# Letting TensorE sum half the transition columns of a chunked delta-rule recurrence

## Chip, cores and metric

One NeuronCore of a Trainium2 chip runs the whole program. The metric is the device time of one execution in microseconds; for the kernel before it is the median of three runs. One further execution was profiled, and the rows below are from it.

## The reference, cut to what matters

The program is a stack of two transformer layers with adaptive layer norm (attention and a mixture of experts in each). The change lies in the attention of the second layer, which is a gated delta rule:

```
def step(S, inp):                       # S: (batch, head, 8, 16)
    q_t, k_t, v_t, g_t, b_t = inp
    S = S * jnp.exp(g_t)[..., None, None]
    mem = jnp.einsum('bhk,bhkv->bhv', k_t, S)
    delta = (v_t - mem) * b_t[..., None]
    S = S + jnp.einsum('bhk,bhv->bhkv', k_t, delta)
    o_t = jnp.einsum('bhk,bhkv->bhv', q_t, S)
    return (S, o_t)
_, o = jax.lax.scan(step, S0, (qt, kt, vt, gt, bt))
```

There are 2 batches of 512 tokens, 16 heads, keys of DK = 8 and values of DV = 16 numbers.

## The kernel before

The recurrence is cut into chunks of C = 8 tokens, NB = 64 chunks a head. For every chunk the kernel forms a transition matrix M (8 x 8), an offset N (8 x 16), and, for each of its 8 tokens t, a query row that acts on the state at the start of the chunk and an output row that does not depend on the state. What is then sequential is a scan of 63 steps, S(n+1) = M S(n) + N. 128 partitions hold 32 pairs of head and batch times 4 groups of chunks (NCG = 4), CC = 16 chunks in each.

All engines follow an order that is written out by hand; semaphores tie them together. These are the stages around the change, in each engine's own order:

- **VectorE.** For each key column k it forms an offset product (`offset_product`, L2250, 128x2048), whose sum over 8 terms TensorE makes, and a transition product (`products`, L2250, 128x1024), whose sum over 8 terms VectorE makes itself, in a tree of three additions (`pair_sum` at L2259 twice, `last_sum` at L2262). After the columns 0 and 1 it forms the 8 query products (L2290), then does columns 2 to 7. It adds the decay on the diagonal of M (L2304, semaphore `m_done`), forms the output products of tokens 0 to 5 (L360; `O_OWN` = 6) and starts the scan: per step two multiplications (L2324, they read M from PSUM) and two reductions (L2331). Every eighth step waits for one more spread of M (`m_spread`), every fourth for one more slot of offsets (`n_slot`).
- **TensorE.** It sums the offset products (L1536, 8 matmuls with the identity per column), then the query products (L1543, L1545; t + 2 matmuls for token t, banks 0 and 1), spreads M over the partitions for steps 0 to 7 and 8 to 15 (`spread_m`, L1558, banks 6 and 7), waits for the copies of the queries (`qp_in`), sums the output products t = 0 to 6 (`o_sum`, L1528, t + 1 matmuls of 128x256 each, banks 0 to 3), spreads steps 16 to 23, sums output 7, and then sums the state products of unit 0 (L1589), spreads steps 24 to 31, sums unit 1, and so on in turn. A gather (L1575) stands behind units 2 and 4. A unit is 8 chunks.
- **ScalarE.** It copies the offset sums out of PSUM (L1051), then the two halves of the query rows (L1055, semaphore `qp_in`), then fills slots of offsets for the scan (`n_slot`, L1066) between copies of state sums (L1073).
- **SyncE.** It sends the offsets to DRAM and back (L647, L650), then the query rows once both copies are there (L653), and reads them back for each group of partitions (L643, `qB_first` and `qB_rest`, 8 transfers each).
- **GpSimd.** From the first scan step on it forms output products 6 and 7 (L360); for the last one it waits for a number of `n_sum` that stands for TensorE's output sum 3. Then it forms the state products of one unit after another (L367), the first one after `qB_first`, each after the scan has passed its chunks.

Of the kernel before, what the change touches and what calls it, by code (L numbers as in the profile page):

```python
# [26 lines left out]
ACT = mybir.ActivationFunctionType  # L27
# [18 lines left out]
DK, DV = 8, 16  # L46
# [20 lines left out]
C = 8  # L67
# [4 lines left out]
CT = S // NCG  # L72
CC = CT // C
# [6 lines left out]
XR = DV + DK  # L80
# [55 lines left out]
def program(nc, a, out):  # L136
    with ExitStack() as ctx:
# [3 lines left out]
        s = Sems(lambda name: ctx.enter_context(nc.semaphore(name)))  # L141
        psum = ctx.enter_context(nc.psum_tensor("psum", [P, 8, 512], F32))
        bank = [psum[:, i, :] for i in range(8)]
# [4 lines left out]
        arena = sb("arena", [P, ARENA])  # L148
# [6 lines left out]
        ident = sb("ident", [P, P])  # L155
# [77 lines left out]
        def in_parts(name, shape):  # L233
# [35 lines left out]
        mprod = [arena[:, 3 * DV * CT + n * DK * CT:3 * DV * CT + (n + 1) * DK * CT]  # L269
                 .rearrange("p (j x c) -> p j x c", j=C, x=DK) for n in range(2)]  # L270
        assert 3 * DV * CT + 2 * DK * CT <= end
        Nsb = arena[:, end:end + DV * CT]
        Msb = v2[:, 0:CC * DK * DK]
        Nscan = arena[:, end + 4 * CT * DK + 2 * CT:][:, 0:DV * CT]
# [98 lines left out]
        O_OWN = C - 2  # L373
# [315 lines left out]
        def _(pool):  # L689
            ch = Chain(pool, s["pool"])  # L690
# [61 lines left out]
            for i in range(1, C):  # L752
                ins = pool.tensor_tensor(pair_row(Di, i)[:, 0:i, :], pair_row(Di, i - 1),
                                         dec3[:, i, :].unsqueeze(1).broadcast_to((P, i, CC)), ALU.mult)
# [1 line left out]
                    ch.link(ins)  # L756
            ins.then_inc(s["decays"], 1)

            pool.wait_ge(s["x_prod"], 2 * C + O_OWN)
            pool.wait_ge(s["scan_lo"], 1)  # L760
            for t in range(O_OWN, C):
                if t == C - 1:
                    pool.wait_ge(s["n_sum"], DK + 3)
                o_product(pool, t).then_inc(s["x_prod"], 1)
            pool.wait_ge(s["x_prod"], 3 * C)

            pool.wait_ge(s["qB_first"], 16 * VG * 2)
            for u, (n0, count) in enumerate(UNITS[:SUMMED + 1]):
# [6 lines left out]
                for v in range(VV if u < SUMMED else VV // 2):  # L775
                    ins = state_product(pool, u, v) if u < SUMMED else last_product(pool, 0, v)
# [39 lines left out]
        def _(act):  # L816
# [165 lines left out]
            for n in range(2 * CONV):  # L982
                w = CONVW + 2 * CONV + n
                ins = act.activation(taps[:, n, :], ident[:, :], ACT.Identity, scale=cols[:, w:w + 1])
# [67 lines left out]
                               n_bank(k).rearrange("p (g v c) -> p g v c", g=VG, v=VV), ACT.Copy).then_inc(s["n_in"], 1)  # L1052
            for x in range(2):
                act.wait_ge(s["n_sum"], DK + x + 1)
                act.activation(Qp.rearrange("p (x c t) -> p t x c", x=DK, c=CC)[:, 4 * x:4 * x + 4],  # L1055
                               bank[x].rearrange("p (t x c) -> p t x c", t=4, x=DK), ACT.Copy)\
                   .then_inc(s["qp_in"], 1)

            def n_slot(q):

                if q == 0:
                    act.wait_ge(s["n_to"], 16 * VG)
                if q >= 2:
                    act.wait_ge(s["scan_lo"], 8 * (q - 1))
                    act.wait_ge(s["scan_hi"], 8 * (q - 1))
                act.activation(pa[:, q % 2, :, :, :, DK].rearrange("p n v k -> p (n v k)"),  # L1066
                               Nscan[:, q * 4 * VV * DK:(q + 1) * 4 * VV * DK], ACT.Copy).then_inc(s["n_slot"], 1)

            def state_out(u):
# [4 lines left out]
                               unit_of(bank[4 + u % 2], u).rearrange("p (v c t) -> p v c t", v=VV, t=C),  # L1074
                               ACT.Copy).then_inc(s["state_out"], 1)

            n_slot(0)
            n_slot(1)
            for q in range(2, NB // 4):
                n_slot(q)  # L1080
                if q % 2 and q >= 5:
                    state_out((q - 5) // 2)
# [72 lines left out]
        def _(pe):  # L1155
# [48 lines left out]
            for b in range(B):  # L1204
                normed(0, b)
                for k in range(KD):
                    ins = pe.matmul(bank[4 + b][:, :], wdown[:, k, :], hT[:, k, half(b)],
                                    start=(k == 0), stop=(k == KD - 1))
                ins.then_inc(s["lat"], 1)

            for pair in range(2):
                for b in range(B):
                    pe.wait_ge(s["lat_in"], b + 1)
                    for t in (pair, 2 + pair):
                        pe.matmul(bank[4 * b + t][:, :], wup[:, t, :], lat[:, half(b)],
                                  start=True, stop=True).then_inc(s["up"], 1)
# [5 lines left out]
            for n in range(MODC):  # L1222
                layer, lo = (0, 2 * D + 512 * n) if n < 2 else (1, 512 * (n - 2))
                for k in range(KD):
                    ins = pe.matmul(bank[1 + n // 4 * 2][n % 4 * Q:n % 4 * Q + B, :], ccol[:, layer * KD + k, :],
                                    wmod[layer][:, k, lo:lo + 512], start=(k == 0), stop=(k == KD - 1))
# [3 lines left out]
            for m in range(NT // 2):  # L1230
                for x in range(2):
                    ins = pe.matmul(bank[2 * m][:, x * D:(x + 1) * D], lat[:, tile(2 * m + x)], wv,
                                    start=True, stop=True)
# [4 lines left out]
            for x in range(2):  # L1238
                for n in range(4):
                    ins = pe.transpose(bank[5 + 2 * x][:, tile(n)], mod_rows[:, x, tile(n)], ident[:, :])  # L1240
# [213 lines left out]
            for m in range(16):  # L1454
                ins = pe.matmul(bank[4 + m // 4][:, tile(m % 4)], mod[:, 1, GA + m // B, m % B:m % B + 1].broadcast_to((P, P)), ident[:, :],
                                start=True, stop=True)
# [66 lines left out]
            pe.wait_ge(s["ld_sel"], 64)  # L1523

            def o_sum(t):
                pe.wait_ge(s["x_prod"], 2 * C + t + 1)
                for j in range(t + 1):
                    ins = pe.matmul(bank[t // 2][:, t % 2 * 256:(t % 2 + 1) * 256], ident[:, :],  # L1528
                                    o_prod(t)[:, j].rearrange("p x c -> p (x c)"),
                                    start=(j == 0 and t % 2 == 0), stop=False, skip_group_check=True)  # L1530
                return ins
# [5 lines left out]
                                    start=(j == 0), stop=(j == C - 1), skip_group_check=True)  # L1537
                ins.then_inc(s["n_sum"], 1)

            for t in range(C):  # L1540
                pe.wait_ge(s["x_prod"], DK + t + 1)
                to = bank[t // 4][:, t % 4 * CT:(t % 4 + 1) * CT]
                pe.matmul(to, ident[:, :], qa[:, t * CT:(t + 1) * CT], start=True, stop=False, skip_group_check=True)  # L1543
                for j in range(t + 1):
                    ins = pe.matmul(to, ident[:, :], q_prod(t)[:, j].rearrange("p x c -> p (x c)"), start=False,  # L1545
                                    stop=(j == t), skip_group_check=True)
                if t % 4 == 3:
                    ins.then_inc(s["n_sum"], 1)

            def spread_m(h):  # L1550

                if h == 0:
                    pe.wait_ge(s["m_done"], 1)
                    pe.wait_ge(s["n_in"], DK)
                if h >= 2:
                    pe.wait_ge(s["scan_lo"], 2 * 8 * (h - 1))
                    pe.wait_ge(s["scan_hi"], 2 * 8 * (h - 1))
                pe.matmul(bank[6 + h % 2][:, :], selg[:, h // 2, :], Msb[:, h % 2 * 512:(h % 2 + 1) * 512],  # L1558
                          start=True, stop=True).then_inc(s["m_spread"], 1)

            spread_m(0)
            spread_m(1)
            pe.wait_ge(s["qp_in"], 2)
            for t in range(O_OWN):
                ins = o_sum(t)
# [203 lines left out]
        def _(dve):  # L1769
# [479 lines left out]
            def product(to, k, lo, hi):  # L2249
                return dve.tensor_tensor(to, Xt[:, :, lo:hi, :],  # L2250
                                         Ru[:, C + k].unsqueeze(2).broadcast_to((P, C, hi - lo, CC)), ALU.mult)
# [9 lines left out]
            def last_sum(k):  # L2261
                return ch.mark(dve.tensor_tensor(M3[:, k], mprod[k % 2][:, 0], mprod[k % 2][:, 1], ALU.add))  # L2262
# [29 lines left out]
                                  ALU.mult).then_inc(s["x_prod"], 1)  # L2292
            ch.need(quartered)
            state["ended"][1] = last_sum(1)
            for k in range(2, DK):
                products(k)
                if k > 2:
                    ch.need(quartered)
                    state["ended"][(k - 1) % 2] = last_sum(k - 1)
                quartered = tree(k)  # L2300
            ch.need(quartered)
            ch.need(last_sum(DK - 1))
            diag = Msb.rearrange("p (c e) -> p c e", c=CC)[:, :, 0:DK * DK:DK + 1]
            dve.tensor_tensor(diag, diag, by_step(A0)[:, C - 1, :].unsqueeze(2)  # L2304
                              .broadcast_to((P, CC, DK)), ALU.add).then_inc(s["m_done"], 1)
# [406 lines left out]
```

## Time and profile before

| | |
|---|---|
| median of three runs | 811.95 us (810.09 to 814.3) |
| profiled execution | 814.66 us, span 812.9 us |
| TensorE matmuls busy | 754.6 us, 93% of the span |
| VectorE busy | 535.0 us, 66% |
| ScalarE busy | 268.1 us, 33% |
| GpSimd busy | 218.5 us, 27% |
| granted TensorE clock, mean | 0.977 |

Times in the rows are microseconds from the start of the span. The part that the change touches lies between 494 and 567 us. A matmul of float32 shows as two records. In the timeline a row is a run of equal instructions: its start, the time from the start of the first to the end of the last, the engine, line and operation, the tile written and read, the shape and the number of records. A bracket tells how long the engine had been idle ahead of it and what released it.

### The profile page before, as it was taken

Reading aid. Unit: us, or ns where it says so; the run is one execution under the profiler, and the core shown is the slowest. Engines: PE = TensorE matmul, PEld = TensorE weight load, DVE = VectorE, ACT = ScalarE, POOL = GpSimd, SP = SyncE. Lnnn points to the kernel's source line nnn. Section 1 sums busy time; section 2 is a strip of 40 time slices with the busy share of each in tenths; the row PEclk is TensorE's granted clock in tenths of the full one; section 3 lists DMA queues with packets and bytes.
Section 4 is the critical chain, followed back from the end, with each engine's and each line's share of the span. In section 5 each row is a group of like instructions: output and inputs, shape, how many; then the busy total and the mean of one; then the engine's idle time right before and its main releaser. Section 6 shows DMA issues by size and latency. Waiting matters only on the chain. (4 is left out here: it accounts for less than half of the span.)

```text
span 812.9 us, 11547 instructions
## 1 busy us (share of the span) xinstructions
PE 754.6 (93%) x4010; PEld 555.8 (68%) x4019; DVE 535.0 (66%) x1323; ACT 268.1 (33%) x424; POOL 218.5 (27%) x188
## 2 busy tenths in 40 slices
PE   5988999999999999999999499999987999999995
PEld 4422332467788888887545388777863999999995
DVE  4797997268555555554799989999677453343345
ACT  2465677544334343433573212021341100000000
POOL 4542000022223232321012000577102344444321
PEclk9999999989999999999999899999998999999997
DMA  8595000100111111131031503400005999999972
GB/s 299 153 208 107 2 3 2 44 35 20 45 53 42 55 41 56 40 114 61 3 115 52 220 0 100 134 1 1 1 28 184 349 347 337 341 352 343 338 260 86
DMA packets 39333, 101.04 MB, mean 124 GB/s; under 512 B 5374, under 2 KB 19894, under 8 KB 38326
## 3 DMA queue, kind: packets, MB, share of 16 engines
q1 hardware_dynamic: 35334, 91.06, 34.7%
q0 software_dynamic: 3504, 8.98, 2.9%
q8 instruction: 27, 0.44, 0.2%
q10 hardware_dynamic: 448, 0.39, 0.2%
q14 instruction: 20, 0.16, 0.1%
HBM read 84.17 MB, written 16.44 MB: 124 GB/s over the span
## 5 line engine op out<-in xcount | busy, mean ns | idle before, releaser
L1381 PE MATMUL psum<-xr,wr 128*128 128x512 f32 x600 | 146.8, 396 | 1.0 <-DVE arena L2043 1.0
L1381 PEld LDWEIGHTS psum<-xr,wr 128*128 128x128 f32 x600 | 114.6, 191 | 25.6 <-issue 1.7
L735 POOL TENSOR_TENSOR wr<-ring,wr 128x512 fp32r<-128x512 f32 (+1 forms) x50 | 55.0, 1118 | 240.0 <-ACT wr L918 147.5
L1703 PEld LDWEIGHTS psum<-arena 128*128 128x128 f32 x700 | 83.5, 192 | 3.2 <-issue 1.5
L1703 PE MATMUL psum<-arena 128*128 128x128 f32 x700 | 84.0, 276 | 1.1 <-ACT arena L1134 1.1
L1713 PE MATMUL psum<-arena 128*128 128x256 f32 x350 | 81.4, 380 | 0.0
L2509 DVE TENSOR_SCALAR arena<-psum,arena 128x256 f32<-128x256 f32 x35 | 16.9, 484 | 93.8 <-PE psum L1713 93.8
L1891 DVE TENSOR_REDUCE small<-psum 128x1 f32<-128x512 f32 x112 | 71.1, 685 | 9.9 <-PE psum L1257 9.2
L1392 PE MATMUL psum<-hr,wr 128*128 128x512 f32 x300 | 76.6, 392 | 0.9 <-DVE hr L1980 0.9
L2006 DVE TENSOR_TENSOR hid<-hid,psum 128x512 f32<-128x512 f32 x50 | 34.4, 688 | 60.2 <-ACT hid L924 60.0
L893 ACT ACTIVATE arena<-psum 128x1024 f32<-128x1024 f32 x64 | 63.1, 1023 | 29.3 <-PE psum L1267 28.5
L1713 PEld LDWEIGHTS psum<-arena 128*128 128x128 f32 x350 | 63.9, 191 | 7.1
L1392 PEld LDWEIGHTS psum<-hr,wr 128*128 128x128 f32 x300 | 56.2, 188 | 13.0 <-issue 1.3
L1134 ACT ACTIVATE arena<-psum 128x256 f32<-128x256 f32 x35 | 13.4, 383 | 152.8 <-PE psum L1692 152.8
L931 ACT ACTIVATE hr<-hid 128x512 fp32r<-128x512 f32 x50 | 31.6, 632 | 78.6 <-DVE hid L2029 68.5
L1980 DVE TENSOR_TENSOR hr<-hid,hr 128x512 fp32r<-128x512 f32 x50 | 35.0, 700 | 34.0 <-ACT hr L931 33.8
L797 POOL DMA_INDIRECT z_scratch<-arena x32 | 31.6, 988 | 80.6 <-DVE arena L2509 80.6
L791 POOL DMA_INDIRECT arena<-h_scratch,arena x35 | 36.2, 1035 | 59.3 <-DVE arena L2482 48.9
L2541 DVE TENSOR_SCALAR arena<-psum,arena 128x128 f32<-128x128 f32 x175 | 48.2, 342 | 2.8 <-PE psum L1703 2.8
L1257 PE MATMUL psum<-arena 96*128 96x512 bf16 x128 | 45.7, 390 | 1.7 <-DVE small L1891 1.5
L924 ACT ACTIVATE hid<-psum 128x512 f32<-128x512 f32 x50 | 29.9, 597 | 46.6 <-PE psum L1381 46.6
L1257 PEld LDWEIGHTS psum<-arena 96*128 96x128 bf16 x128 | 12.2, 98 | 43.2 <-DVE small L1891 24.7
(392 smaller groups left out, 1214.3 us busy)
## 6 DMA issues: line engine op xcount, KB each, us to landing
arena<-in_w1u SPq DMA_DIRECT2D x35, 642.5 KB, 5.9
arena<-in_w1d SPq DMA_DIRECT2D x35, 640.0 KB, 5.4
ring<-in_w SPq DMA_DIRECT2D x25, 384.0 KB, 3.0
z_scratch<-w_a SPq DMA_DIRECT2D x4, 768.0 KB, 7.2
arena<-z_scratch SPq DMA_DIRECT2D x8, 384.0 KB, 6.5
arena<-part_scratch SPq DMA_DIRECT2D x9, 256.0 KB, 7.4
qkv_scratch<-arena SPq DMA_DIRECT2D x4, 512.0 KB, 2.6
arena<-qkv_scratch SPq DMA_DIRECT2D x4, 512.0 KB, 4.0
```

The lines of the kernel that those rows point to most:

```text
L735: pool.tensor_tensor(wr0[:, k, LO, part], ring0[:, k, part], wr0[:, k, HI, part], ALU.subtract).then_inc(s["w0_lo"], 1)
L791: pool.indirect_dma_start(xg[:, r % NXG, :], None, h_dram, bass.IndirectOffsetOnAxis(ap=tok_i[:, r:r + 1], axis=0))\
L893: act.activation(pexp[:, lo:lo + 2, :], psum[:, 2 + p % 2 * 2:4 + p % 2 * 2, :], ACT.Exp, scale=HD ** -0.5).then_inc(s["exp"], 1)
L1257: pe.matmul(to, Qt[t][0:KR, j, b * S + qt * P:b * S + (qt + 1) * P], Kt[t][0:KR, j, half(b)], start=True, stop=True).then_inc(s["bank_full ...
L1381: ins = pe.matmul(bank[2 * b + m][:, :], wr0[:, k, w, lo:lo + P], xr[:, x, f, half(b)], start=(f == 0 and (w, x) == PARTS[0]), stop=(f == ...
L1392: ins = pe.matmul(bank[4 + 2 * m + b][:, :], wr0[:, k, w, lo:lo + P], hr[:, b, x, :], start=(first and (w, x) == PARTS[0]), stop=(last and ...
L1703: ins = pe.matmul(bank[2 + r % 2 * 3 + k // 2][:, tile(k % 2)], wup1[:, r % NW, lo:lo + P], xgT[:, r % 2, f, :], start=(f == 0), stop=(f = ...
L1713: ins = pe.matmul(bank[1][:, 0:D], hact[:, r % 2, tile(k)], wdn1[:, r % NW, k * D:(k + 1) * D], start=(k == 0), stop=(k == NC1 - 1))
L1891: dve.tensor_reduce(own[:, at16:at16 + 1], full("scores", n), AX, ALU.max, negate=True).then_inc(s["bank_free"], 1)
L1980: dve.tensor_tensor(hr[:, b, LO, :], hid[:, 2 + b, :], hr[:, b, HI, :], ALU.subtract).then_inc(s[f"{name}_lo"], 1)
L2006: return dve.tensor_tensor(hid[:, 2 + b, :], hid[:, b, :], bank[2 * b + 1][:, :], ALU.mult)
L2541: ins = dve.tensor_scalar(hact[:, r % 2, tile(k)], bank[2 + r % 2 * 3 + k // 2][:, tile(k % 2)], bias, 0.0, ALU.add, ALU.max)
```

## The change

The transition columns 4 to 7 (`M_PE`) are no longer summed by VectorE in a tree. VectorE forms their products into four buffers of their own (`mterms`, in the place of the offset products that TensorE has summed by then) right behind the query products, TensorE sums them into halves of banks 2 and 6 between the offset sums and the query sums, and ScalarE copies them into M, two columns at a time. VectorE waits for these copies ahead of the diagonal. Columns 0 to 3 stay as they were.

On TensorE the spreads for steps 0 to 15 now stand behind the query sums t = 0 to 5, and the query sums t = 6 and 7 behind the spreads. On ScalarE the first half of the query rows is copied ahead of the first two slots of offsets, these wait for the first spread, and the second half of the query rows is copied behind them. The counts that are waited for grow by the new increments.

```diff
+        M_PE, M_BANKS = range(4, DK), (2, 6)
+        mterms = [arena[:, at0:at0 + DK * CT].rearrange("p (j x c) -> p j x c", j=C, x=DK)
+                  for at0 in (2 * DV * CT, 2 * DV * CT + DK * CT, 0, DK * CT)]
...
-            pool.wait_ge(s["x_prod"], 2 * C + O_OWN)
+            pool.wait_ge(s["x_prod"], 2 * C + len(M_PE) + O_OWN)
...
-                    pool.wait_ge(s["n_sum"], DK + 3)
+                    pool.wait_ge(s["n_sum"], DK + 5)
...
             for x in range(2):
                 act.wait_ge(s["n_sum"], DK + x + 1)
+                act.activation(Msb.rearrange("p (c k x) -> p k x c", c=CC, k=DK)[:, M_PE[0] + 2 * x:M_PE[0] + 2 * x + 2],
+                               bank[M_BANKS[x]][:, 0:2 * CT].rearrange("p (k x c) -> p k x c", k=2, x=DK),
+                               ACT.Copy).then_inc(s["n_in"], 1)
+
+            def queries_in(x):
+                act.wait_ge(s["n_sum"], DK + 2 + x + 1)
                 act.activation(Qp.rearrange("p (x c t) -> p t x c", x=DK, c=CC)[:, 4 * x:4 * x + 4],
...
+            queries_in(0)
+            act.wait_ge(s["m_spread"], 1)
             n_slot(0)
             n_slot(1)
+            queries_in(1)
...
-            for t in range(C):
+            for n, k in enumerate(M_PE):
+                pe.wait_ge(s["x_prod"], 2 * C + n + 1)
+                for j in range(C):
+                    ins = pe.matmul(bank[M_BANKS[n // 2]][:, n % 2 * CT:(n % 2 + 1) * CT], ident[:, :],
+                                    mterms[n][:, j].rearrange("p x c -> p (x c)"),
+                                    start=(j == 0), stop=(j == C - 1), skip_group_check=True)
+                if n % 2:
+                    ins.then_inc(s["n_sum"], 1)
+
+            def queries(t):
...
+            for t in range(O_OWN):
+                queries(t)
             spread_m(0)
             spread_m(1)
+            for t in range(O_OWN, C):
+                queries(t)
             pe.wait_ge(s["qp_in"], 2)
...
-            for k in range(2, DK):
+            for n, k in enumerate(M_PE):
+                if n % 2 == 0:
+                    dve.wait_ge(s["n_sum"], DK - 2 + n // 2)
+                product(mterms[n], k, DV, XR).then_inc(s["x_prod"], 1)
+            for k in range(2, M_PE[0]):
                 products(k)
...
-            ch.need(last_sum(DK - 1))
+            ch.need(last_sum(M_PE[0] - 1))
+            dve.wait_ge(s["n_in"], DK + 2)
```

## Rows read from the trace of the kernel before

**Rows 1.** Busy time, granted clock and DMA share in two stretches.
```profile
506.70:515.80 9.10, 5.83 (x23) 4.42 (x24) 9.00 (x12) 1.78 (x3) 0.00 (x0) 1.00 0.75 206
...
530.00:567.00 37.00, 34.05 (x176) 27.84 (x175) 37.00 (x183) 7.90 (x16) 27.91 (x26) 1.00 0.00 1
```

The columns of rows 1 are the stretch and its length, the busy time of PE, PEld, DVE, ACT and POOL with their records, the granted TensorE clock, the DMA share and GB/s.

**Rows 2.** Timeline of VectorE, from the last query product to the scan.
```profile
494.63 1.21 DVE L2250 TENSOR_TENSOR arena<-arena 128x1024 f32<-128x1024 f32 x1
...
504.19 1.22 DVE L2250 TENSOR_TENSOR arena<-arena 128x1024 f32<-128x1024 f32 x1
...
506.60 1.22 DVE L2250 TENSOR_TENSOR arena<-arena 128x1024 f32<-128x1024 f32 x1
...
509.52 0.39 DVE L2304 TENSOR_TENSOR arena<-arena,rt 128x128 f32<-128x128 f32 x1
509.82 6.09 DVE L360 TENSOR_TENSOR arena<-arena 128x256 f32<-128x256 f32 x6
515.83 0.48 DVE L2324 TENSOR_TENSOR arena<-arena,psum 128x128 f32<-128x128 f32 x2
```

**Rows 3.** Timeline of VectorE at scan steps 16 and 24.
```profile
528.87 0.47 DVE L2324 TENSOR_TENSOR arena<-arena,psum 128x128 f32<-128x128 f32 x2
...
535.38 0.47 DVE L2324 TENSOR_TENSOR arena<-arena,psum 128x128 f32<-128x128 f32 x2
```

**Rows 4.** The chain that ended last, at the end of the scan.
```profile
567.32 3.28 DVE arena L385 x6
```

**Rows 5.** Timeline of TensorE.
```profile
496.68 0.39 PE L1543 MATMUL psum<-xn,ident 128*128 128x128 f32 x2
...
502.71 0.39 PE L1543 MATMUL psum<-xn,ident 128*128 128x128 f32 x2
...
509.97 1.99 PE L1558 MATMUL psum<-arena 128*128 128x512 f32 x4 [3.30 <-DVE arena L2304]
511.79 12.25 PE L1528 MATMUL psum<-arena,ident 128*128 128x256 f32 x56
523.88 1.02 PE L1558 MATMUL psum<-arena 128*128 128x512 f32 x2
524.79 3.72 PE L1528 MATMUL psum<-arena,ident 128*128 128x256 f32 x16
...
532.92 1.02 PE L1558 MATMUL psum<-arena 128*128 128x512 f32 x2
533.83 3.72 PE L1589 MATMUL psum<-arena,ident 128*128 128x256 f32 x16
537.38 1.02 PE L1558 MATMUL psum<-arena 128*128 128x512 f32 x2
...
542.93 3.73 PE L1575 MATMUL psum<-hid,arena 128*128 128x128 f32 x32
```

**Rows 6.** Timeline of ScalarE.
```profile
496.88 1.10 ACT L1051 ACTIVATE arena<-psum 128x256 f32<-128x256 f32 x2 [5.80 <-PE psum L1536]
...
506.71 1.11 ACT L1055 ACTIVATE xn<-psum 128x512 f32<-128x512 f32 x1 [5.58 <-PE psum L1545]
509.75 0.67 ACT L1066 ACTIVATE arena<-arena 128x128 f32<-128x128 f32 x2 [1.94 <-DMA arena<-n_scratch]
```

**Rows 7.** Timeline of GpSimd.
```profile
516.26 8.48 POOL L360 TENSOR_TENSOR arena<-arena 128x1792 f32<-128x1792 f32 x2 [83.78 <-DVE arena L2324]
524.82 8.96 POOL L367 TENSOR_TENSOR arena<-hT,arena 128x512 f32<-128x512 f32 x8
534.82 4.50 POOL L367 TENSOR_TENSOR arena<-hT,arena 128x512 f32<-128x512 f32 x4 [1.05 <-DVE arena L2331]
```

**Rows 8.** SyncE's issues of the query transfers; landing times of L643.
```profile
507.84 0.33 SPq L653 DMA_DIRECT2D q_scratch<-xn  x1
510.76 3.58 SPq L643 DMA_DIRECT2D hT<-q_scratch  x8
...
DMA to landing us min/median/max: 2.4/3.2/4.7
```

More of the change, by code:

```diff
@@ L762, in _ @@
                 if t == C - 1:
-                    pool.wait_ge(s["n_sum"], DK + 3)
+                    pool.wait_ge(s["n_sum"], DK + 5)
                 o_product(pool, t).then_inc(s["x_prod"], 1)
-            pool.wait_ge(s["x_prod"], 3 * C)
+            pool.wait_ge(s["x_prod"], 3 * C + len(M_PE))
             pool.wait_ge(s["qB_first"], 16 * VG * 2)
@@ L1525, in o_sum @@
             def o_sum(t):
-                pe.wait_ge(s["x_prod"], 2 * C + t + 1)
+                pe.wait_ge(s["x_prod"], 2 * C + len(M_PE) + t + 1)
                 for j in range(t + 1):
```

## The prediction

> **What bounds the kernel now.** I began with the busy time of each engine in the stretches around the change. VectorE is the engine to follow: it is busy 9.00 of the 9.10 us before the scan begins and 37.00 of the last 37.00 us of the scan [rows 1]. The timeline of VectorE shows what that work is. From the last query product on it does one column of the transitions after another, a product (L2250) and a tree of additions for each. The diagonal follows at 509.52, the output products of steps 0 to 5 take 509.82 to 515.83, and then the scan starts [rows 2]. The scan is 63 dependent steps. Eight steps take 535.38 - 528.87 = 6.51 us, 0.814 us a step, with nothing between them [rows 3]. The chain of waits takes over behind the scan, at 567.32 [rows 4], so what moves the end of the scan moves the end of the kernel.
>
> The timeline of TensorE is the second view, because the scan reads its matrices from PSUM. TensorE sums offsets without a pause until 496.68 and queries until about 506.7, waits 3.30 us for the diagonal, spreads matrices for scan steps 0 to 15 at 509.97 and then sums seven output rows before it spreads steps 16 to 23 at 523.88 [rows 5]. The scan needs that third spread at 528.87 [rows 3]: its last matmul ends at 524.90, so there are about 4.0 us in hand. This slack is the number on which the forecast turns.
>
> **The change, part by part, on VectorE.** Until 494.63 its order is unchanged. It then forms four products, for columns 4 to 7, without trees. The row of such a product has 1.21 us [rows 2], so 4 x 1.21 = 4.84, and it is done at 499.47. Their waits cost nothing: they ask for offset sums 6 and 7, and these precede the eighth, whose 16 records of 12.09 / 56 = 0.216 us, the rate of the output sums of the same shape, end in front of 496.68 [rows 5]. Columns 2 and 3 follow. A column repeats after 506.60 - 504.19 = 2.41 us, and from the last product to the diagonal are 509.52 - 506.60 = 2.92 us [rows 2]. So the diagonal can start at 499.47 + 2.41 + 2.92 = 504.80, against 509.52. The saving is four trees less the waits in them, 4.7 us. The copies of TensorE's sums that it now waits for come next.
>
> **On TensorE.** It gets 4 columns x 8 matmuls of 128x128. The trace has none of these; the nearest are the query sums: the six rows t = 0 to 5 have 27 matmuls and take 502.71 - 496.68 = 6.03 us, 0.223 us each [rows 5]. So 32 x 0.223 = 7.14 us, and the four columns end at 496.68 + 7.14 = 503.82. The lower bound is 0, if TensorE had been waiting anyway, which rows 5 exclude; the upper one is the price of the offset sums of double width, twice as much. I take 7.14, the same shape. The products stand ready in time: the first at 495.84, the fourth at 499.47, and TensorE reaches that one's sum at 502.0.
>
> ScalarE copies each pair of columns. Two such 128x256 copies take 1.10 us [rows 6], one a little over half of it, so the last one ends at about 504.7. This is level with VectorE's own 504.80, and the diagonal is done at about 505.2. The output products take 6.0 us as before [rows 2], and VectorE is ready for the scan at 511.1 to 511.2.
>
> The queries t = 0 to 5 fill TensorE from 503.82 to 509.85, and the first two spreads come there, 509.85 to 511.67, against 509.97 before. So the spreads are as late as before, but VectorE used to do output products for another 4 us behind them. ScalarE's first offset slot waits for the first spread, ready at 510.9 at the latest, and its 0.4 us [rows 6] end before the first reduction asks, near 511.5. The start of the scan is thus 515.83 - 511.1 = 4.7 us earlier.
>
> **What is given back.** Behind the spreads TensorE now has queries t = 6 and 7. Before they ran from 502.71 to ScalarE's start at 506.71 [rows 5, 6], so 3.96 us: 511.67 to 515.63. Then output sums write the banks that the queries were in, so TensorE waits for ScalarE's copy of them, 1.11 us plus the hand-over [rows 6], and starts at 516.85, where before it started at 511.79. The seven output sums take 523.88 - 511.79 = 12.09 us [rows 5] in either kernel. The third spread is then at 516.85 + 12.09 = 528.94 and its matmul ends at 529.96 or so. The scan wants it after 16 steps, at 511.1 + 16 x 0.814 = 524.1. It stands still for about 5.9 us, and step 16 begins at 530.0 against 528.87: the whole gain is gone and 1.1 us more.
>
> The next spread follows the same queue. Behind the third come the eighth output sum and the state sums of unit 0, which take 3.55 us each (from 533.83 to 537.38 for one [rows 5]). So the fourth is at 528.94 + 0.91 + 3.55 + 3.55 = 536.95 and ends at 537.97. The scan wants it at 530.0 + 6.51 = 536.5, and begins step 24 at 538.0 instead of 535.38. That is **2.6 us late**. From there TensorE is ahead again. The fifth spread is at 541.4 for step 32 at 544.5. The sixth, behind unit 2 (its products are formed on GpSimd from 537.0 to 541.5, 4.50 us [rows 7]) and a gather of 3.73 us [rows 5], ends at 550.5 for step 40 at 551.0. The eighth, at 563.7, has 0.4 us over step 56. These two are the thin places.
>
> **Other queues.** On ScalarE the slot for steps 8 to 11 now stands behind the second query copy, done at 516.8. The slot is done at 517.2 and needed at 511.1 + 6.5 + 0.4 = 518.0: hidden by 0.8 us. On SyncE the copy of the queries to DRAM is issued at 516.9 rather than 507.84. The eighth read back was issued at about 513.9 and so comes at 523.0, and lands 4.7 us later at worst [rows 8], 527.7. GpSimd forms state products only then. Its last output product waits for output sum 3, ready at 521.2, and takes 4.5 of the 8.48 us of the pair [rows 7], to 525.7. Then unit 0's products from 527.7 at worst to 532.2. TensorE asks for them at 533.4, so this is covered by 1.2 us; without that cover each microsecond costs one. Unit 1's products end at 536.7, asked for at 537.9.
>
> **Sum.** Start of the scan -4.7, stall at step 16 +5.9, stall at step 24 +1.5, rounding aside +2.6 us at the scan's end and from there to the end of the kernel. The profiled execution took 814.66 us, with a span of 812.9, so I expect about 817.3 and a span of 815.5 in its like. It lies 2.7 us above the median of 811.95; applied to the median the forecast is **814.6 us**, 0.3% more.
>
> **The rivals.**
> 1. The change does what it seems to: the earlier start is kept, and the time is 811.95 - 4.7 = 807.2. For that TensorE would have to reach the third spread 4.8 us sooner, before 524.1. That the engine is idle in places speaks for it (3.30 us before 509.97 [rows 5]), but this idle time is filled by the new sums. Chance 0.06.
> 2. Only the first stall comes. This takes 1.5 us out of the path to the fourth spread, for instance if the wait for the query copy or the output sums come out shorter. +1.1 us, 813.1. Chance 0.08.
> 3. The queries come back late. If the reads of the queries land past 528.9, the state products of unit 0 decide the fourth spread. Landing 2 us past it would make +4.6 us, 816.6, and the thin places at steps 40 and 56 would add up to 1 us. Against it stands the worst landing in [rows 8]. Chance 0.06.
> 4. TensorE loses its clock in the new pause of 1.2 us before the output sums. In this trace its granted clock was 1.00, the level of 2.4 GHz, in 506.70 to 515.80, which holds a pause of 3.30 us [rows 1, 5], so a shorter one should not do it. If it did, the seven output sums of 12.09 us at half the clock would take 12.1 us more, and the time would be some 826.7. Chance 0.02. The Trainium skill, page "TensorE: Matmul & The Clock Gate", section "What's actually happening", has the engine fall to half its clock after it has been idle, which would speak against a change that puts a pause ahead of a packed stretch; here the trace does not bear it out for the longer pause.
>
> The forecast case, two stalls and +2.6 us, has 0.78.
>
> **Range and chances.** A difference below 0.5%, 4 us, can hardly be told from no change here; the three runs shown spread from 810.09 to 814.3. The bounds are 807.9 and 816.0. The forecast case lies within them, 1.4 us from the upper one; with the scatter of the medians I give it 0.66 inside and 0.12 above. Rival 2 adds 0.08 to no change, rivals 3 and 4 add 0.08 to slower, and rival 1 is faster, 0.06. The forecast case alone reaches from 812.5 to 816.5. With rival 2 and the scatter below, and the near part of rival 3 above, the range is 810.2 to 817.3.
>
> **What would show each step.** The diagonal done at about 505.2 and the first step at 511.1 with two spreads at 509.9. A pause of TensorE of about 1.2 us, ended by ScalarE's copy of the queries, near 516. VectorE idle about 5.9 us before step 16 and 1.5 us before step 24, both ended by the spread matmul, and no idle time in the scan otherwise. The end of the scan at 569.9. I am wrong if VectorE runs through step 16 without a pause, if the four column sums take TensorE more than 8 us, if the diagonal waits well past 504.8, or if GpSimd's first state products start past 529.

## The result

The kernel before had a median of 812.76 us in 10 runs (810.09 to 814.45), the changed one 817.63 us in 10 runs (815.62 to 821.37). The ratio is 1.006, with a 95% interval of 1.0035 to 1.0085: slower, by 4.9 us where 2.6 were forecast. The median lies 0.3 us above the upper end of the range. The forecast stood on the median of three runs, 811.95; over ten runs that median is 0.8 us higher.

The profiled execution of the changed kernel took 816.03 us with a span of 813.3. Its stretch ahead of the stage was 3.2 us shorter than in the trace of before, so all times of the stage have to be read as distances. I measure them from one event, the anchor: the first transition product behind the query products. That product stood at 494.63 in [rows 2], and is at 491.45 here. Timeline of VectorE, changed kernel:

```profile
491.45 5.76 DVE L2275 TENSOR_TENSOR arena<-arena 128x1024 f32<-128x1024 f32 x5
...
501.56 0.40 DVE L2334 TENSOR_TENSOR arena<-arena,rt 128x128 f32<-128x128 f32 x1 [0.34 <-ACT arena L1058]
501.87 6.10 DVE L363 TENSOR_TENSOR arena<-arena 128x256 f32<-128x256 f32 x6
507.88 0.49 DVE L2354 TENSOR_TENSOR arena<-arena,psum 128x128 f32<-128x128 f32 x2
...
526.79 0.49 DVE L2354 TENSOR_TENSOR arena<-arena,psum 128x128 f32<-128x128 f32 x2 [5.78 <-PE psum L1579]
...
534.55 0.49 DVE L2354 TENSOR_TENSOR arena<-arena,psum 128x128 f32<-128x128 f32 x2 [1.15 <-PE psum L1579]
...
566.51 3.22 DVE L388 TENSOR_TENSOR arena<-arena 128x256 f32<-128x256 f32 x6
```

The diagonal comes 10.11 us behind the anchor, where it came 14.89 behind it [rows 2]. The scan starts at +16.43 instead of +21.20. It is then idle for 5.78 us ahead of step 16 and for 1.15 us ahead of step 24. VectorE's last products are at +75.06 where they were at 567.32 - 494.63 = +72.69 [rows 4].

Timeline of TensorE, changed kernel. L1555 are the new sums, L1579 the spreads, L1540 the output sums:

```profile
493.50 7.31 PE L1555 MATMUL psum<-arena,ident 128*128 128x128 f32 x64
500.65 0.39 PE L1564 MATMUL psum<-xn,ident 128*128 128x128 f32 x2
...
506.68 1.88 PE L1579 MATMUL psum<-arena 128*128 128x512 f32 x4
508.40 0.38 PE L1564 MATMUL psum<-xn,ident 128*128 128x128 f32 x2
508.62 1.73 PE L1566 MATMUL psum<-arena,ident 128*128 128x128 f32 x14
510.18 0.39 PE L1564 MATMUL psum<-xn,ident 128*128 128x128 f32 x2
510.41 1.95 PE L1566 MATMUL psum<-arena,ident 128*128 128x128 f32 x16
513.54 12.35 PE L1540 MATMUL psum<-arena,ident 128*128 128x256 f32 x56 [1.18 <-ACT xn L1064]
525.73 1.02 PE L1579 MATMUL psum<-arena 128*128 128x512 f32 x2
526.59 3.62 PE L1540 MATMUL psum<-arena,ident 128*128 128x256 f32 x16
530.04 3.62 PE L1614 MATMUL psum<-arena,ident 128*128 128x256 f32 x16
533.49 1.02 PE L1579 MATMUL psum<-arena 128*128 128x512 f32 x2
```

TensorE works from the offset sums to the last query without a gap, has one pause of 1.18 us ended by the copy of the queries, and reaches the third spread at 525.73 and the fourth at 533.49. Set 3.18 us forward to the scale of [rows 5], these are 528.91 and 536.67; before they were at 523.88 and 532.92.

ScalarE and GpSimd in the changed kernel:

```profile
497.28 0.63 ACT L1058 ACTIVATE arena<-psum 128x256 f32<-128x256 f32 x1 [2.47 <-PE psum L1555]
500.85 0.61 ACT L1058 ACTIVATE arena<-psum 128x256 f32<-128x256 f32 x1 [2.95 <-PE psum L1555]
```
```profile
508.31 3.99 POOL L363 TENSOR_TENSOR arena<-arena 128x1792 f32<-128x1792 f32 x1 [79.96 <-DVE arena L2354]
518.21 4.53 POOL L363 TENSOR_TENSOR arena<-arena 128x2048 f32<-128x2048 f32 x1 [5.91 <-PE psum L1540]
522.87 8.97 POOL L370 TENSOR_TENSOR arena<-hT,arena 128x512 f32<-128x512 f32 x8
```

The second new copy ends at 501.46, 0.1 us before the diagonal, and VectorE had waited 0.34 us for it: the copies, not VectorE's own work, set the diagonal. GpSimd waits 5.91 us for output sum 3, as worked out, and begins the state products at 522.87, which is before anyone needs them.

For the experiments I use the first transposition behind the scan (L1604, here L1629) as the far end, since there all engines have met. In the kernel before and in the changed one it is, from the timelines of TensorE:

```profile
578.15 0.66 PE L1604 MATMUL psum<-ident,arena 128*128 128x128 f32 x4 [1.17 <-DVE arena L2350]
```
```profile
577.30 0.66 PE L1629 MATMUL psum<-ident,arena 128*128 128x128 f32 x4 [1.17 <-DVE arena L2380]
```

That makes a **stage** of 83.52 us before and 85.85 us changed: +2.33.

### The profile page after: what moved, and what is told of

Same layout as the page of the kernel before. It is cut to its first block and busy times, and to the rows that moved or that the text cites. A ratio compares the mean times of both kernels' runs of the same rounds, so it can differ in the third digit from the quotient of the medians.

```text
span 813.3 us, 11667 instructions
## 1 busy us (share of the span) xinstructions
PE 759.4 (93%) x4074; PEld 562.7 (69%) x4083; DVE 530.5 (65%) x1311; ACT 268.6 (33%) x426; POOL 218.5 (27%) x188
```

## The experiments

**The changed kernel again**, with no edit.

> This is the changed kernel once more, unaltered. Two theories stand. A: the change costs what its stage shows, 2.4 us (from the fourth of the products behind the query products to VectorE's last products the profile after has 75.06 us, the one before 72.69), and the rest of the measured 4.9 us is scatter of the stretches ahead of and behind the stage, where the clock dips fall differently in each execution. Then the median is 1 to 4 us over that of the kernel before, and the stage shows 75.0 to 75.1 us again. B: the change costs about 5 us and at least 2 of them outside its stage. Then the difference comes out at 4 to 6 us again, and the parts of the profile ahead of or behind the stage are 2 us longer than before.

Median 816.65 us in 12 runs against 814.08 in 35 of the kernel before; ratio 1.0036 (1.0007 to 1.0066). Stage 85.84 us. The stage repeats to 0.01 us; the whole time does not, and this time the difference is 2.6 us. This favours A, but 4.9 us still lies inside the interval.

**Spreads early, four columns.**

```diff
                 if t == 3:
                     ins.then_inc(s["n_sum"], 1)
+                    spread_m(2)
+            spread_m(3)
             o_sum(O_OWN)
-            spread_m(2)
             o_sum(C - 1)
...
-                if 0 < u < NHALF - 2:
-                    spread_m(u + 2)
+                if u < NHALF - 4:
+                    spread_m(u + 4)
...
-                if q % 2 and q >= 5:
-                    state_out((q - 5) // 2)
-            state_out(SUMMED - 1)
+                if q % 2 and q >= 9:
+                    state_out((q - 9) // 2)
+            for u in range((NB // 4 - 1 - 9) // 2 + 1, SUMMED):
+                state_out(u)
```

> The changed kernel, with the spreads for steps 16 to 23 behind output sum 3, those for steps 24 to 31 behind output sum 5, each later one a unit earlier, and ScalarE's copies of state sums four steps later in its order. Theory A: both stalls of the scan go, the scan starts and runs as in the changed kernel and ends 6.5 to 7 us sooner. But TensorE then has 52.8 us of work from its first output sum to the end of unit 6 without a gap and ends the stage itself: the last gather starts about 0.4 us later than in the kernel before, measured from the first column product, and the time is that of the kernel before, -0.5 to +1 us in the stage and 2 us below the changed kernel. Rival: the late spreads are the only loss, TensorE has room, and the gain of 4.7 us comes out whole: 807 to 809.

Stage 84.23 us, +0.71. Median 817.29 us, ratio 1.0034 (1.0002 to 1.0066). From VectorE's and TensorE's timelines:

```profile
564.40 4.36 DVE L388 TENSOR_TENSOR arena<-arena 128x256 f32<-128x256 f32 x6 [4.46 <-PE psum L1616]
```
```profile
514.19 4.58 PE L1541 MATMUL psum<-arena,ident 128*128 128x256 f32 x20 [1.18 <-ACT xn L1064]
...
567.56 7.62 PE L1602 MATMUL psum<-hid,arena 128*128 128x128 f32 x64
```

The scan has no stall. It ends 4.46 us ahead of 564.40, at +67.8 and so some 7.2 us sooner than in the changed kernel, and then VectorE waits for a state sum. Between its first output sum and the last gathers TensorE is busy 52.35 of 53.37 us (windows view of TensorE: the stretch and its length, busy time with its records, granted clock, DMA share, GB/s):

```profile
514.19:567.56 53.37, 52.35 (x261) 1.00 0.19 50
```

This part of the theory holds: repairing the order gives back 1.6 us of 2.3 and none of the 4.7, because TensorE is now the engine that ends the stage. The rival is out. The median did not follow the stage, 817.29 against 816.65 for the changed kernel in the same comparison; a difference of 1.6 us cannot be read from these medians.

**All query sums ahead of the spreads**, as in the kernel before, with four columns on TensorE.

```diff
-            for t in range(O_OWN):
+            for t in range(C):
                 queries(t)
             spread_m(0)
             spread_m(1)
-            for t in range(O_OWN, C):
-                queries(t)
...
             queries_in(0)
-            act.wait_ge(s["m_spread"], 1)
+            queries_in(1)
             n_slot(0)
             n_slot(1)
-            queries_in(1)
```

> The changed kernel with the old order of spreads and queries on TensorE and ScalarE: four columns are summed on TensorE, all eight query sums follow, then the spreads. By the theory of the queue on TensorE the first spread ends at 514.7 of the profile before, the scan starts near 514.9, TensorE has no pause for the query copy, the third spread comes at 527.7 and the fourth at 535.7. The scan then stalls 0.8 us at step 16 and 1.4 at step 24, and the stage is 1.3 us longer than before, 74.0 us by the measure of the profile, 1.1 us shorter than that of the changed kernel. The rival, that the earlier start of the scan is of use in the changed kernel, has this one slower than the changed kernel by 3 us or more.

Stage 84.39 us: +0.87 to the kernel before, where +1.3 was expected, and 1.46 us shorter than the changed kernel. Median 815.07, ratio 1.0022 (0.9996 to 1.0049). VectorE's timeline:

```profile
510.91 0.48 DVE L2351 TENSOR_TENSOR arena<-arena,psum 128x128 f32<-128x128 f32 x2 [3.65 <-PE psum L1578]
...
524.64 0.48 DVE L2351 TENSOR_TENSOR arena<-arena,psum 128x128 f32<-128x128 f32 x2 [0.57 <-PE psum L1578]
...
532.40 0.49 DVE L2351 TENSOR_TENSOR arena<-arena,psum 128x128 f32<-128x128 f32 x2 [1.16 <-PE psum L1578]
```

The scan starts 3.65 us later than VectorE could, and the stage is still shorter. Putting the first spreads ahead of the last queries, the second half of the change, cost 1.5 us of the stage, since it moved the last queries and their copy in between the first spreads and the output sums.

**Two columns on TensorE, spreads early, output sum 4 ahead of the wait for the query copy.**

```diff
-        M_PE, M_BANKS = range(4, DK), (2, 6)
+        M_PE, M_BANKS = range(6, DK), (2, 6)
...
+            o_sum(4)
             pe.wait_ge(s["qp_in"], 2)
-            for t in range(O_OWN):
+            for t in range(4):
                 ins = o_sum(t)
-                if t == 3:
-                    ins.then_inc(s["n_sum"], 1)
-            o_sum(O_OWN)
+            ins.then_inc(s["n_sum"], 1)
             spread_m(2)
+            o_sum(5)
+            o_sum(O_OWN)
+            spread_m(3)
             o_sum(C - 1)
...
-                if 0 < u < NHALF - 2:
-                    spread_m(u + 2)
+                if 0 < u < NHALF - 3:
+                    spread_m(u + 3)
```

ScalarE's copies of state sums stand two scan slots later, and the counts fit two columns.

> Only two columns, 6 and 7, are summed on TensorE; output sum 4 goes ahead of the wait for the query copy; the third spread is behind output sum 3, the fourth ahead of output sum 7, each later one a unit earlier. Theory A: the diagonal is done at 507.6 of the profile before and the scan starts at 513.5, 2.3 us sooner, with no stall; TensorE ends its unit sums in time, the last gather starts 2.1 us sooner, and the stage is 70.3 us by the measure of the profile against 72.69. The median is about 2 us below the kernel before. Rival: TensorE is as full as with four columns, or another wait comes in, and the time is that of the kernel before or above.

Stage 81.66 us, -1.86. Median 811.29 in 13 runs against 814.08; ratio 0.9982, 0.9958 to 1.0006. VectorE's timeline, from the diagonal to the end of the scan; nothing in it waits for a spread:

```profile
508.27 0.39 DVE L2337 TENSOR_TENSOR arena<-arena,rt 128x128 f32<-128x128 f32 x1
508.57 6.09 DVE L363 TENSOR_TENSOR arena<-arena 128x256 f32<-128x256 f32 x6
...
566.26 3.75 DVE L388 TENSOR_TENSOR arena<-arena 128x256 f32<-128x256 f32 x6
```

With the anchor at 495.92, VectorE's last products are at +70.34, 2.35 us sooner than before and as expected. The stage gains 0.5 us less than that, because TensorE's last sums and gathers now end it.

**The changed kernel a third time.**

> The changed kernel a third time. Its stage had 75.06 and 75.03 us in two profiles against 72.69, a price of 2.35 us that does not vary. The two comparisons had it 4.9 and 2.6 us (medians) over the kernel before, with intervals of 2 us either way. Theory A, the stage alone: 2.35 us lies within the interval again, and the mean granted clock of the runs, lower than that of the kernel before in both sets (0.974 and 0.975 against 0.977), is no lower this time or the difference goes with it. Theory B, something outside the stage adds 1 to 2 us: 3.5 to 4.5 us again, with a lower mean clock again.

Median 815.91 us against 813.10 in 29 runs; ratio 1.0031 (1.0009 to 1.0054). Stage 85.83 us. The difference is 2.8 us. The mean clock of the runs was 0.9751 against 0.9779, lower as in the sets before.

**The kernel before as a candidate.**

> The kernel before, unaltered, run as if it were a candidate. Both theories expect the time of the kernel before. How far it comes out from it, and how far its mean clock does, is what a comparison of this size cannot tell: I expect up to 1.5 us and 0.001. Its stage should have 72.7 us in its own profile.

Median 813.53 against 813.10, ratio 1.0009 (0.9986 to 1.0031), stage 83.49 us, mean clock 0.9783 against 0.9779. Equal kernels came out 0.4 us apart here, with an interval from 1.1 us less to 2.5 us more.

**The two-column version again.**

> The version with two columns on TensorE and early spreads once more. Its stage was 1.9 us shorter than before, measured to the first transposition behind the scan, 81.66 against 83.52, and its median 1.5 us lower with an interval that just reached zero. Expected 81.7 us again and a median 1 to 3 us below the kernel before; the rival is that the first result was scatter and the time is that of the kernel before.

Median 811.94 against 813.10, ratio 0.999 (0.9972 to 1.0008), stage 81.67 us. The stage repeats; the whole time is lower in both comparisons, 2.8 and 1.2 us, and each interval reaches just past no change. It is faster in its stage by 1.9 us; a gain of the whole kernel is likely and not shown.

**Only the third spread early.**

```diff
                 if t == 3:
                     ins.then_inc(s["n_sum"], 1)
+                    spread_m(2)
             o_sum(O_OWN)
-            spread_m(2)
             o_sum(C - 1)
```

> The changed kernel with the third spread behind output sum 3 instead of 6 and nothing else moved. That takes the stall at step 16 away, 5.8 us. If the fourth spread is what decides, it is as late as before, the scan stands still 7.0 us at step 24 in place of 1.15, and the stage has the length of the changed kernel's within 0.1 us (75.0, and 85.8 to the first transposition). If each stall were paid by itself, the stage would be 5 us shorter, 70.1.

The only wait of the scan in VectorE's timeline:

```profile
530.60 0.48 DVE L2354 TENSOR_TENSOR arena<-arena,psum 128x128 f32<-128x128 f32 x2 [7.03 <-PE psum L1579]
```

One stall of 7.03 us ahead of step 24, none at step 16, and a stage of 85.84 us. The larger stall of the changed kernel, 5.78 us, costs nothing by itself. The two are one delay, and the fourth spread sets it.

**Two columns, order of the changed kernel.** The first hunk of the two-column diff alone, with the counts that go with it.

> Two columns on TensorE, with the changed kernel's order of spreads, queries and output sums. By the queue the scan starts at 513.5 of the profile before, the third spread ends at 527.8 (1.2 us late for step 16) and the fourth at 535.8 (1.5 us late for step 24), so the stage is 0.4 us longer than before: 83.9 us to the first transposition against 83.52. Rival: the number of columns alone makes the faster version faster, then it has 81.7 without early spreads.

Stage 83.67 us, +0.15, 0.2 below what was expected, with two stalls in VectorE's timeline:

```profile
525.81 0.49 DVE L2354 TENSOR_TENSOR arena<-arena,psum 128x128 f32<-128x128 f32 x2 [1.23 <-PE psum L1579]
...
533.58 0.48 DVE L2354 TENSOR_TENSOR arena<-arena,psum 128x128 f32<-128x128 f32 x2 [1.16 <-PE psum L1579]
```

**The early spreads alone**, in the kernel before, with the order that the two-column version has behind the queries. All eight query sums stay ahead of the first spreads.

> The kernel before, all columns on VectorE, with the order of spreads, output sums and state sums of the faster version. Its scan had no stall, so there is nothing to take away, and output sum 4 now waits for VectorE: the stage is 83.5 to 84.0 us to the first transposition. Rival: the early spreads alone make the faster version faster, then it has 82 us or less.

Stage 84.18 us, +0.66, 0.2 above what was expected. With two columns the new order is worth 83.67 - 81.66 = 2.0 us, with none it costs 0.7. It helped where TensorE's queue was late for the scan. Where it was not, VectorE's last products stand at +72.70 as before, and TensorE ends the stage: its spread at 553.09 has to wait for the scan, and from there to the last gather TensorE works without a pause. From TensorE's timeline, this kernel and, in the second fence, the same 30 records with two columns:

```profile
512.22 8.43 PE L1529 MATMUL psum<-arena,ident 128*128 128x256 f32 x30 [2.34 <-DVE arena L360]
...
553.09 1.10 PE L1559 MATMUL psum<-arena 128*128 128x512 f32 x2 [0.60 <-DVE arena L2334]
```
```profile
514.33 6.64 PE L1541 MATMUL psum<-arena,ident 128*128 128x256 f32 x30
```

The 30 records took 1.8 us longer here. The granted clock was 0.50, the level of 1.2 GHz, from 514.00 to 516.00, behind pauses of 3.29 us (for the diagonal) and 2.34 us (for output products), which stand 1.98 us of spreads apart:

```profile
514.00:516.00 2.00, 2.00 (x6) 0.50 1.07 238
```

The 1.8 us did not reach the end of the stage, since the later waits for the scan took them in: from the spread at 553.09 to the first transposition are 23.65 us here and 23.67 from the same spread with two columns.

**The rest: time outside the stage.** By now the stage accounted for 2.3 us, and one thing showed outside it. The time between the span and the whole execution was 1.75 to 1.89 us in every timed run of the kernel before and of the two-column version, but 2.4 to 3.1 us in 22 of 58 runs in the five four-column sets, whose means are 2.1 to 2.2 us. The expectations of the next two count this over the first four sets, where it is 17 of 46 runs and not of 47. They lengthen TensorE's program in the kernel before by 64 records, as many as the four columns add.

```diff
+            for _ in range(64):
+                pe.matmul(bank[7][:, 0:2], identb[:, :], identb[:, 0:2], start=True, stop=True)
```

> The kernel before with 64 idle matmuls of two columns behind TensorE's last one, under the final work of VectorE and SyncE, so TensorE's program is as long as with four columns and no instruction ahead of them changes. In the runs so far the time outside the span was 1.75 to 1.86 us in every run of the kernel before and of the two-column version, but over 2.4 us in 17 of 47 timed runs of the four-column ones, and their mean granted clock was lower by 0.002 to 0.003. If the length of the program does this, some four runs in ten show over 2.4 us here too. If the work of the four columns does it, none does, and the time is that of the kernel before within 1.5 us.

All 12 runs had 1.75 to 1.99 us outside the span. Median 812.40 against 814.29 in 23 runs, ratio 0.9994 (0.9969 to 1.0019), stage 83.50 us.

The other has the same lines, into bank 2, ahead of the first offset sum.

> The kernel before with the same 64 idle matmuls in TensorE's pause of 10.9 us ahead of the first offset sum. By the length of the program it looks as the version with them at the end; the stage keeps its 83.5 us to the first transposition. If they lie in the pause they cost nothing, and the clock after them may be granted earlier, which can bring up to 2 us ahead of the stage. If only the place of later instructions in memory matters, this one has the runs over 2.4 us outside the span and the one with the matmuls at the end has none.

Four of 12 runs had 2.37 to 2.95 us outside the span, the others 1.77 to 1.86. Median 814.48 against 814.29, ratio 1.0004 (0.9984 to 1.0023), stage 83.50 us. The timeline of TensorE has them in its pause:

```profile
451.35 1.74 PE L1534 MATMUL psum<-identb 128*128 128x2 bf16 x64
462.33 12.88 PE L1538 MATMUL psum<-arena,ident 128*128 128x256 f32 x45 [9.24 <-DVE arena L2252]
```

So the longer time outside the span does not need the work of the four columns. It comes with as many instructions put in ahead of the rest of TensorE's program, and it did not come with the same number at its end. On the mean it is 0.3 to 0.4 us. How the place of the instructions does it is not shown.

This trace shows one thing more. Behind the wait for the diagonal, as long as in [rows 5], the granted clock was not 1.00 but 0.55 on the mean, and the first two spreads took 3.26 us up to the next sum instead of 1.82. Timeline of TensorE, then the windows view with the columns of [rows 1]:

```profile
506.25 3.43 PE L1560 MATMUL psum<-arena 128*128 128x512 f32 x4 [3.30 <-DVE arena L2306]
```
```profile
506.25:509.51 3.26, 3.26 (x4) 1.47 (x5) 3.26 (x5) 0.55 (x2) 0.00 (x0) 0.55 0.40 114
```

The stage kept its 83.50 us: VectorE did not wait for these spreads.

## Why the prediction came out as it did

**The steps up to the scan** came out to 0.1 us, one of them partly by luck. Expected and measured, as distances from the anchor: diagonal 10.2 and 10.11 us, start of the scan 16.5 and 16.43, first spread 15.2 and 15.23. The price of a column sum, taken from the query sums, was right: the four end where the queries start, 500.65 - 491.45 = 9.20, and 503.82 - 494.63 = 9.19 was forecast. VectorE itself was ready for the diagonal at +9.77 (501.56 less its wait of 0.34), 0.4 us sooner than the 10.17 worked out for it. The forecast had the copies level with it, and they stood in for the difference.

**What is given back** was right as a mechanism and nearly in size: pause 1.2 and 1.18 us, third spread at 34.3 and 34.28, stalls 5.9 and 5.78, then 1.5 and 1.15. The fourth spread came 0.3 us sooner than forecast, because output and state sums followed each other every 3.45 us (526.59, 530.04) and not every 3.55 as in [rows 5]. The end of the scan was 2.37 us late where 2.6 was forecast. The sum booked the start and two stalls as separate terms; that only the fourth spread counts was in its working and not stated. The run with the third spread alone made early shows it.

**The thin places** at steps 40 and 56 did not break; the changed kernel's scan has no other wait. The state products were in time, so rival 3 did not happen. Nor did rival 4: the granted clock was 1.00 from 513.5 to 567.0, behind the pause of 1.18 us. The windows view of the changed kernel:

```profile
513.50:526.80 13.30, 13.26 (x59) 11.32 (x60) 7.52 (x38) 1.52 (x4) 8.46 (x5) 1.00 0.77 197
526.80:567.00 40.20, 38.20 (x197) 31.99 (x196) 38.96 (x189) 7.49 (x16) 29.20 (x27) 1.00 0.00 1
```

Columns are those of [rows 1]. The reason given against rival 4 was weaker than it looked, though. It rested on one trace, in which the clock stayed at 1.00 behind a pause of 3.30 us. The kernel before as a candidate and the one with matmuls at the end show the same (3.30 and 3.31 us), but the one with matmuls ahead shows 0.55 behind the same pause. The six profiles that have the pause of 1.18 or 1.19 us all show 1.00 behind it. The price of rival 4, 12.1 us, had all seven output sums at half the clock. In the kernel with the early spreads alone, where the clock did fall among these sums, they took 1.8 us more.

**The step that failed** is the last of the sum: that the 2.6 us at the scan's end are what is lost "from there to the end of the kernel", and that they can be laid as they are on 811.95, the median of three runs. Against that number the changed kernel came out 5.7 us higher and not 2.6. Of these, 0.8 us are the base: ten runs of the kernel before have a median of 812.76. The stage is 2.3 us, where 2.6 were forecast. About 0.4 us is time outside the span, 2.24 us on the mean of this set against 1.80 in the kernel before. That leaves 2.1 of the 5.7 us.

In the two repeats the same rest is -0.1 and 0.1 us (2.6 and 2.8 less 2.7), so much of it was scatter between sets of runs. How large that scatter is, all sets together show. Take the stage's difference away from the difference of the medians: 2.5, 0.3, 2.5, 0.1 and 0.5 us are left in the five four-column sets, and -0.9, 0.7, 0.5, -1.9 and 0.2 us in the two-column version's two, the kernel before as a candidate and its two longer forms. The first five are 1.5 us higher on the mean, of which some 0.3 is the time outside the span, but either kind spreads over 2.4 us or more. In the second repeat, 0.5 us are left for the changed kernel and as much for the unaltered one beside it. So about 1 us that comes with four columns, outside the stage, is neither shown nor excluded.

It may have to do with the clock. The mean granted clock over the runs was 0.974 to 0.975 in all five sets with four columns, and 0.976 to 0.978 in those of the kernel before, its two longer forms and the two-column version. In the profiles of the four-column kernels every stretch below full clock lies outside the stage. I have no run that tells whether the four columns cause this, so that stays open. The single profile shows the same scatter: the changed kernel's took 816.03 us where 817.3 was forecast for its like, with a stretch ahead of the stage that was 3.2 us shorter. The range gave this scatter too little room above: with a forecast 1.4 us under the bound for slower, 0.12 beyond that bound was too low.

## What to carry to other kernels

When work moves from the engine that leads to one that is idle now and then, write out the second engine's queue up to the next few results that the first one waits for, not only up to the one that is freed. Here the idle time was there, but the deadline was two items further down, and of 4.8 us gained at the start 7.1 were asked back. Moving half as much, and putting each deadline ahead of work that nobody waits for yet, made the stage 1.9 us shorter; either of the two alone made it longer. And a forecast laid on a median of three runs inherits that median's scatter, here 0.8 us, a third of the effect that was forecast.

## What the runs showed of the hardware

- The same stage repeats to 0.03 us from execution to execution (85.85, 85.84, 85.83; 83.52, 83.49; 81.66, 81.67), while the whole time of one kernel scatters by more than 10 us (809.07 to 821.98 in 35 runs). Over these 35 runs, 0.01 less mean granted clock went with some 5 us more span (5.0 to 5.5, without and with the slowest run).
- Behind a pause of 3.30 us, 3.31 in one case, TensorE's granted clock was 1.00 in three profiles of the kernel before and its longer form, and 0.55 over the next 3.26 us in a fourth. Behind a pause of 1.18 or 1.19 us it was 1.00 in six of six.
- A 128x128 float32 matmul costs TensorE half of a 128x256 one: 32 of them took 7.15 us (493.50 to 500.65 in the changed kernel), 28 of the wide ones 12.19 us (513.54 to 525.73).
- The time between the span and the whole execution has two levels, about 1.8 and 2.4 to 3.1 us, and the higher one appeared only with more instructions in the middle of TensorE's program, in some of the runs. 64 two-column matmuls of bfloat16 took 1.74 us.
